# A place in DRAM for each batch's q and k halves, and another order of the two score streams in a pair step

**Profile.** How to read it: one execution, slowest core, us unless ns; L and a number is a source line. 1 busy time by engine, 2 the same in 40 slices (tenths; PEclk the granted TensorE clock), 3 DMA queues, 4 the chain that set the end, 5 groups by cost and what they waited for, 6 DMA issues and landing times.

```text
span 2224.2 us, 47763 instructions
## 1 busy us (share of the span) xinstructions
PE 1832.2 (82%) x15898; PEld 1346.6 (61%) x15898; DVE 1230.6 (55%) x3686; ACT 915.5 (41%) x1894; POOL 929.4 (42%) x889
## 2 busy tenths in 40 slices
PE   5947889898888854439999295999999899999997
PEld 5944566666556534427777294766666666666665
DVE  4866778888788743325554632445444544544442
ACT  4534556565566532113332112444444444433342
POOL 3841333333333320002222002566666666666655
PEclk9978999999999975559999555999999999999999
DMA  5614455555455521110000003233343333333312
GB/s 161 211 28 91 105 120 121 122 122 121 115 123 124 119 55 33 46 46 22 29 29 30 9 2 134 82 106 86 89 104 89 86 89 100 89 85 88 85 26 28
DMA packets 211856, 186.32 MB, mean 84 GB/s; under 512 B 157136, under 2 KB 192464, under 8 KB 205648
## 3 DMA queue, kind: packets, MB, share of 16 engines
q1 hardware_dynamic: 184912, 141.12, 23.7%
q0 software_dynamic: 26880, 44.36, 9.4%
HBM read 134.51 MB, written 50.44 MB: 83 GB/s over the span
## 4 chain that ended last, share of the span: by engine, by line
issue 31%; POOL 17%; DMA 16%; SPq 15%; PE 11%; DVE 4%; PEld 4%; ACT 2%; POOLq 1%; DVEq 0%; ACTq 0%; PEldq 0%
SPq L416 12%; POOL arena L566 6%; DMA q_halves<-arena 5%; DMA score_table<-arena 4%; DMA out<-hidden,arena 4%; POOL arena L592 4%; PEld psum L1487 4%; POOL out L601 3%; PE psum L1523 3%; SPq L447 2%; PE psum L1540 1%; POOL hidden L505 1%; POOL arena L510 1%; DMA arena<-k_halves 1%; ACT arena L637 1%
## 5 line engine op out<-in xcount | busy, mean ns | idle before, releaser
L566 POOL TENSOR_TENSOR arena<-arena 128x376 f16<-128x376 f32 x320 | 350.7, 1186 | 577.3 <-ACT arena L637 561.0
L1523 PE MATMUL psum<-arena,hidden 128*128 128x376 f16 x3072 | 504.1, 324 | 42.5 <-DVE arena L1192 41.6
L1523 PEld LDWEIGHTS psum<-arena,hidden 128*128 128x128 f16 x3072 | 296.8, 98 | 245.6 <-DVE arena L1192 62.9
L637 ACT ACTIVATE arena<-arena 128x376 f16<-128x376 f32 (+5 forms) x642 | 304.2, 476 | 120.0 <-POOL arena L549 60.4
L982 DVE CUSTOM_DVE_ANT_0 arena<-psum,constants 128x188 f32<-128x188 f32 x768 | 230.2, 349 | 143.6 <-PE psum L1257 142.6
L1192 DVE SCALAR_TENSOR_TENSOR arena<-psum,arena 128x376 f32<-128x376 f32 x256 | 140.3, 548 | 283.1 <-ACT arena L822 188.7
L822 ACT ACTIVATE arena<-psum 128x376 f32<-128x376 f32 x256 | 124.0, 484 | 402.0 <-PE psum L1523 396.3
L637 ACT ACTIVATE arena<-psum 128x188 f32<-128x188 f32 (+8 forms) x467 | 173.8, 400 | 255.8 <-PE psum L1409 46.4
L1540 PE MATMUL psum<-hidden,arena 128*128 128x256 f16 (+1 forms) x2304 | 256.7, 273 | 15.2 <-POOL arena L566 15.2
L1540 PEld LDWEIGHTS psum<-hidden,arena 128*128 128x128 f16 (+1 forms) x2304 | 229.0, 103 | 39.8 <-POOL arena L566 18.3
L527 POOL TENSOR_TENSOR arena<-arena 128x376 f16<-128x376 f32 x128 | 115.4, 902 | 213.0 <-ACT arena L637 210.4
(11 more groups left out here) (152 smaller groups left out, 2951.7 us busy)
## 6 DMA issues: line engine op xcount, KB each, us to landing
arena<-q_halves SPq DMA_DIRECT2D x384, 47.0 KB, 2.2
arena<-k_halves SPq DMA_DIRECT2D x384, 47.0 KB, 2.4
arena<-e_g SPq DMA_DIRECT2D x16, 1024.0 KB, 5.0
arena<-e_u SPq DMA_DIRECT2D x16, 1024.0 KB, 5.2
arena<-e_d SPq DMA_DIRECT2D x16, 1024.0 KB, 5.1
arena<-x_t SPq DMA_DIRECT2D x32, 376.0 KB, 3.4
weighed<-arena POOLq DMA_DIRECT2D x32, 376.0 KB, 4.0
token_table<-arena SPq DMA_DIRECT2D x8, 799.0 KB
```

Of the source, the lines that this page charges most:

```text
L566: nc.gpsimd.tensor_tensor(dst, f, hi, ALU.subtract).then_inc(ready, 1)
L637: return nc.scalar.activation(dst, src, ACT.Copy, scale=scale)
L1523: last = mm(bank[2 * (s % 2) + i][:, 0:CHUNK], w_, a, start=n == 0, stop=n == 5)
```

**Timings so far.**

| what | before |
|---|---|
| time, median of 3 | 2210.71 us |
| profiled execution | 2226.03 us |
| its span | 2224.2 us |
| PE busy | 1832.2 us (82%) |
| DVE busy | 1230.6 us (55%) |
| ACT busy | 915.5 us (41%) |
| between 400 and 600 us: PE / DVE / ACT / POOL busy | 175.8 / 163.5 / 119.7 / 75.5 us |
| between 400 and 600 us: granted TensorE clock, DMA share | 1.00, 0.53 |
| idle time of PE ahead of the score matmuls, ended by a read of the k halves, whole run | 36.1 us |
| mean time of one decay multiply (L990) / one maximum (L982) | 748 ns / 349 ns |

**Computes.**

```python
q = x @ W_q
latent_kv = (k + v) @ W_down_kv
k_rec = (latent_kv @ W_up_k).reshape(b, s, H, HD).transpose(0, 2, 1, 3)
v_rec = (latent_kv @ W_up_v).reshape(b, s, H, HD).transpose(0, 2, 1, 3)
scores = jnp.einsum('bhqd,bhkd->bhqk', qh, k_rec) / math.sqrt(d)
scores = scores * decay[None, None, :, :]
attn = jax.nn.softmax(scores, axis=-1)
out = jnp.einsum('bhqk,bhkd->bhqd', attn, v_rec)
return out @ W_o
```

**Modification.** Each batch gets its own place in DRAM for the halves of q and of k, so a write no longer has to wait for earlier reads. The write of q moves ahead of the reads of the inverse sums, the write of k from the start of the next batch's turn to the end of this one. A wait on `s_done` states that QD and KX are free. In a pair step TensorE now does `take_max`, `turned_scores`, `scores` instead of `scores`, `take_max`, `turned_scores`, and VectorE does `times_decay` ahead of `row_max`.

```diff
--- before.py
+++ after.py
@@ -96,7 +96,7 @@
           e_g, e_u, e_d, const, select, blank, value_rows, out):
     xtab = nc.dram_tensor("token_table", (T, ROW), F32)
     sctab = nc.dram_tensor("score_table", (E, T), F32)
-    q_dram, k_dram = ([nc.dram_tensor(f"{n}_halves{i}", (2, 2, 128, S), F16) for i in range(2)] for n in ("q", "k"))
+    q_dram, k_dram = (nc.dram_tensor(f"{n}_halves", (B, 2, 2, 128, S), F16) for n in ("q", "k"))
     o_dram = nc.dram_tensor("weighed", (4, 128, S), F32)
     r_dram = nc.dram_tensor("inverse_sums", (NH, S), F32)
     ctx = ExitStack()
@@ -402,10 +402,10 @@
                         sp.dma_start(v, value_rows if i == 6 else blank).then_inc(blanks_in, 16)
             meet(sp)
 
-            def rows(dram, h2, low):
-                return dram[low, :, :, :].rearrange("c (a h d) n -> h d (c a) n", h=2, d=HD)[h2]
-
-            def read(blocks, dense, dram, lows, par, landed):
+            def rows(dram, c, h2, low):
+                return dram[c, low, :, :, :].rearrange("c (a h d) n -> h d (c a) n", h=2, d=HD)[h2]
+
+            def read(blocks, dense, dram, c, lows, par, landed):
                 for h2 in range(2):
                     for r in range(3):
                         p = h2 * KR + r * HD
@@ -413,46 +413,49 @@
                             dst = blocks[par][p:p + HD, :].rearrange("p (a n) -> p a n", n=CW)[:, :, h2 * HS:h2 * HS + S]
                         else:
                             dst = dense[par][p:p + HD, :].rearrange("p (a n) -> p a n", n=S)
-                        sp.dma_start(dst, rows(dram[par], h2, lows[r])).then_inc(landed[par], 16)
+                        sp.dma_start(dst, rows(dram, c, h2, lows[r])).then_inc(landed[par], 16)
+
+            def write(dram, c, halves, low_ready, landed):
+                if valid(c):
+                    sp.wait_ge(low_ready, c + 1)
+                    hold(sp)
+                    sp.dma_start(dram[c, :, :, :, :].rearrange("l c p n -> p (l c) n"), halves.rearrange("p (m n) -> p m n", m=4)).then_inc(landed, 16)
 
             def spread_halves(b, par):
                 c = b + 2
                 if valid(c):
-                    sp.wait_ge(kl_ready, c + 1)
-                    sp.dma_start(k_dram[par][:, :, :, :].rearrange("l c p n -> p (l c) n"), KS2.rearrange("p (m n) -> p m n", m=4)).then_inc(k_out, 16)
                     if isinstance(c, int) and c < 2:
                         sp.wait_ge(blanks_in, 16 * 9)
                     sp.wait_ge(q_out, 16 * c + 16)
-                    read(QD, None, q_dram, (0, 1, 0), par, s_in)
+                    hold(sp)
+                    at_least(sp, s_done, HP * (c - 1))
+                    hold(sp)
+                    read(QD, None, q_dram, c, (0, 1, 0), par, s_in)
                     sp.wait_ge(k_out, 16 * c + 16)
-                    read(None, KX, k_dram, (0, 0, 1), par, s_in)
+                    hold(sp)
+                    read(None, KX, k_dram, c, (0, 0, 1), par, s_in)
                 if valid(b + 1):
                     at_least(sp, st_done, HP * b)
                     hold(sp)
-                    read(None, QX, q_dram, (0, 1, 0), 1 - par, st_in)
+                    read(None, QX, q_dram, b + 1, (0, 1, 0), 1 - par, st_in)
                 c = b - 1
                 if valid(c):
                     sp.wait_ge(sums_inverse, c + 1)
                     hold(sp)
                     sp.dma_start(r_dram[:, :].rearrange("h (q n) -> (h q) n", q=4), RS[0:64, :]).then_inc(rs_out, 16)
                 if valid(b + 1):
-                    read(KD, None, k_dram, (0, 0, 1), 1 - par, st_in)
-                c = b - 1
+                    read(KD, None, k_dram, b + 1, (0, 0, 1), 1 - par, st_in)
+                write(q_dram, b + 3, QS, ql_ready, q_out)
                 if valid(c):
                     sp.wait_ge(rs_out, 16 * c + 16)
+                    hold(sp)
                     at_least(sp, on_ready, c)
                     hold(sp)
                     heads = r_dram[:, :].rearrange("(j g) n -> g j n", g=4)
                     for g in range(4):
                         sp.dma_start(RD[64 * (g % 2):64 * (g % 2) + 64, g // 2 * S:(g // 2 + 1) * S],
                                      heads[g].unsqueeze(1).broadcast_to((4, HD, S))).then_inc(rd_in, 16)
-                c = b + 3
-                if valid(c):
-                    if not isinstance(c, int) or c >= 2:
-                        sp.wait_ge(st_in[1 - par], 96 * c - 96 * (1 - par))
-                        hold(sp)
-                    sp.wait_ge(ql_ready, c + 1)
-                    sp.dma_start(q_dram[1 - par][:, :, :, :].rearrange("l c p n -> p (l c) n"), QS.rearrange("p (m n) -> p m n", m=4)).then_inc(q_out, 16)
+                write(k_dram, b + 3, KS2, kl_ready, k_out)
             batches(sp, spread_halves)
             meet(sp)
 
@@ -991,8 +994,8 @@
 
             def batch(b, par):
                 for j in range(HP):
+                    times_decay(b, j)
                     row_max(b, par, j)
-                    times_decay(b, j)
                     if j == 0:
                         x_norm(b + 3)
                     elif j == 3:
@@ -1376,9 +1379,9 @@
 
             def batch(b, par):
                 for j in range(HP):
-                    scores(b, par, j)
                     take_max(b, par, j)
                     turned_scores(b, par, j)
+                    scores(b, par, j)
                     weigh(b, par, j)
                     job(b, par, j)
```

**Outcome.** The edit cost 0.69% of the run time.

The changed kernel takes 2228.98 us (median of 5 runs, 2214.87 to 2236.66) against 2210.71 us (2209.63 to 2215.05, 5 runs) for the kernel before. The ratio worked out from all these runs is 1.0069, 95% interval 1.0044 to 1.0093: it is slower by 0.7%, not faster by 2% (the two medians alone differ by 18.3 us, 0.8%). The profiled execution took 2233.88 us, its span is 2232.0 us (before: 2226.03 and 2224.2 us). The profiled execution of the kernel before is itself 15 us above that kernel's median, so the two traces differ by 7.8 us only and show less than half of the loss.

What follows compares the result with a forecast made beforehand. TensorE, busy 175.8 of 200 us in the attention stage, was taken to set most of the pace. 1.1 + 0.3 + 0.1 = 1.5 us a batch, times 30, less a little, gave 43 us: 2168 us, range 2140 to 2196.

Steps and rivals of the forecast that it cites:

- the k stall goes: Attention stage, TensorE before a batch's first scores: k reads land some 2.5 us earlier, ending a 1.1 to 1.5 us wait.
- SyncE reaches the inverse sums earlier, so the division comes earlier: ScalarE's 1.8 us a batch wait for GpSimd's division shrinks, and TensorE's 0.45 us behind ScalarE; counted as 0.3 us.
- TensorE gets the k stall back as time: Attention stage: TensorE's wait for the k halves, once in each batch, becomes a gain of 1.1 us a batch.
- the two small waits of TensorE: Per batch, before the first scores for the k halves and behind ScalarE; gains counted as 1.1 and 0.3 us.
- the new order costs nothing, or gives 0.1 us a batch: Pair step: maximum matmul waits less, VectorE's first work comes 0.24 us later; counted 0 to 0.3 us, 0.1 in the sum.
- The rival that the prediction named: Pair step: VectorE starts behind two matmul triples, 0.24 us times 8 steps times 30 batches; 2225 us, chance of slower 0.05.

**Why the prediction was wrong.**

The prediction said that each batch of 20.0 us (the median batch is 19.6) held a stall of TensorE for the halves of k, 1.1 us of it recoverable, that 0.3 us more would come from an earlier division, and that nothing else would take their place: 1.5 us a batch, 43 us in all, 2168 us. Measured were 2228.98 us against 2210.71 us, slower by 0.7%.

**Main cause: a second loop already held the kernel.** A batch's division (GpSimd) is followed by ScalarE's high half of the attention output and the copies behind it, TensorE's transposes and the pair steps behind them, VectorE's reciprocal of the softmax sums at its fixed place in those steps, the store and read of the inverses through DRAM, and the next division. Before the change TensorE already stood ahead of the transposes for this loop in 6 of the ten batches between 400 and 600 us, 4.5 us in all; with the k stall gone it stood there in all ten, 11.6 us. When the inverse sums were read back for the first batch only, which cuts this loop, the changed kernel went to 2181.82 us against 2205.97 us for the kernel before, ratio 0.9896. That is the number that shows it. This kernel also issued 2.2 us less a batch on SyncE, but SyncE had time to spare in the changed kernel: it stood 67.9 us for the reciprocal between 210 and 720 us.

**Step that held: the k stall goes.** TensorE's idle time for the k halves fell from 25.3 us to nothing that is listed between 210 and 720 us. With only the DRAM places and the order of SyncE's work changed it fell to 0.5 us. But the forecast gave the new order of the pair step no part in it, and that order by itself also took the wait from 36.1 to 6.7 us in the whole run. The forecast also read 4.06 us, the time from q's write to its landing, as time that SyncE stands; SyncE stood 70.8 us for that landing in 24 times between 210 and 720 us, 2.9 us each.

**Step that failed: SyncE reaches the inverse sums earlier, so the division comes earlier.** ScalarE's wait for the division was forecast to shrink from 1.8 us a batch; it grew to 3.2 us. The step took SyncE for the one that set the time of the store. A freed SyncE only stood at VectorE's reciprocal instead, 67.9 us between 210 and 720 us. Reciprocal to division takes 9.73 us before and 9.94 us after: 0.77 us saved ahead of the store, 0.84 us added behind it by the q write that was moved there. The forecast had put no price on the q write at this place.

**Step that failed: TensorE gets the k stall back as time.** Between 210 and 720 us TensorE's idle time ahead of the transposes rose from 12.0 to 33.9 us, which is 22 of the 25 us that left. The forecast had added the two small waits of TensorE as if they were independent. With ScalarE's high half of the output moved one pair step later, the changed kernel fell to 0.9939 of the kernel before (0.992 to 0.9958), while the same edit without the change gave 0.9994 (0.9982 to 1.0006). So, by an estimate from these two ratios, the change is worth about 0.55% once the other loop is relaxed (0.9939 / 0.9994 = 0.9945, two chips, each against its own kernel before), some 12 us and not 43.

**Step that failed: the new order costs nothing, or gives 0.1 us a batch.** Alone it made the kernel slower, ratio 1.0019 (1.0006 to 1.0032). The turned scores now come right behind the maxima and wait for an exponential: in the changed kernel 11.9 us of idle time between 210 and 720 us against 0.4. The rival that the prediction named, VectorE getting its first work of a step 0.24 us later in each of eight steps, gave 2225 us, near the measured 2228.98 us. That nearness is mostly luck: the delay does not add up over the steps (from the DMA of the softmax sums, in step 2, to the end of the reciprocal, behind step 4, it is 5.24 us in place of 5.14), but it does show at two places of a batch. TensorE waits 6.8 us for VectorE's adding of the output ahead of the projections (0.5 before), 0.27 us a batch, and stands 9.2 us ahead of the products with the values (3.1 before). For the second the profile names no releaser; in the one batch looked at, VectorE's work on the maxima (from 508.74 us, 0.71 us long), for which TensorE's program waits there, ends just before TensorE goes on at 509.54 us.

**Why slower and not just equal.** TensorE's idle time between 210 and 720 us, by what it stands ahead of, in us:

| ahead of | before | DRAM part alone | order alone | both |
|---|---|---|---|---|
| scores | 34.0 | 9.2 | 4.8 | 3.5 |
| maxima | 11.3 | 11.8 | 4.3 | 4.3 |
| turned scores | 0.4 | 6.1 | 18.9 | 11.9 |
| transposes | 12.0 | 30.0 | 22.2 | 33.9 |
| projections of q and k | 0.5 | 0.5 | 6.8 | 6.8 |
| products with the values | 3.1 | 3.2 | 9.5 | 9.2 |
| sum | 61.3 | 60.8 | 66.5 | 69.6 |

The DRAM part alone only exchanges the k stall for the second loop's; the new order brings waits for ScalarE's exponential and for VectorE on top, and with both the stall ahead of the transposes is at its longest. The 8.3 us more of idle time are about the 7.8 us by which the two traces differ. The timed ratios were 1.0024 (1.0012 to 1.0035) for the DRAM part alone and 1.0019 (1.0006 to 1.0032) for the order alone, together about 0.4 of the 0.7%; by the width of the intervals the rest may be noise.

TensorE's clock may also play a part; no run isolated it. The five timed runs of the changed kernel spread over 22 us, from 2214.87 us at a mean granted clock of 0.907 to 2236.66 us at 0.894. In its trace the granted clock between 250 and 340 us was 0.91, against 0.96 before, and the four batches there took 86.9 us in place of 80.4. In the later stretch single batches of about 20.7 us stand among ones of 19.3. One of them has the transposes at 456 us; TensorE's timeline of the changed kernel:

```profile
456.34 0.88 PE L1347 MATMUL psum<-constants,arena 94*128 94x94 f32 x4 [1.92 <-ACT arena L640]
457.02 0.68 PE L1274 MATMUL psum<-arena 128*128 128x188 f16 x3
457.49 0.68 PE L1285 MATMUL psum<-arena 96*128 96x188 f16 x3
```

Three matmuls took 0.68 us here in place of 0.41: the lower of the two clock levels, 1.2 GHz against 2.4, after a stall of 1.92 us. The Trainium skill, "TensorE: Matmul & The Clock Gate", section "HAM oscillation — how this bites in real kernels", describes a kernel in which waits for DMA between short runs of matmuls make TensorE start each run at the low clock; this trace agrees for some batches only, since the ten stalls between 400 and 600 us, 11.6 us in all, left the mean clock of that stretch at 0.99. Over 210 to 800 us the mean clock is 0.98 before and 0.97 after, so the clock alone does not carry the difference.

**What to carry to other kernels.**

In a software pipeline, follow each result that comes back round, from one batch to the same point of the next, and ask at each joint whether the next step was waiting for it. The legs of such a loop always add up to the batch; a loop has room only where something arrives before it is wanted. If a second loop makes the busiest engine wait in most batches (here in 6 of ten, 4.5 us), removing the larger stall beside it hands its time to the second one. Judge a freed issuing queue by what it will stand at next (here the reciprocal), and put nothing that can wait, such as a 188 KB write, between a store and its read back. An in-order engine that takes a late result ahead of urgent copies ties its own loop to all others; here moving that one wait a step later turned the change from a loss into a gain, and was worth nothing without it.

**What the runs showed of the hardware.**

The order of two independent groups of matmuls moved a DMA wait without touching a DMA: with the scores last in the pair step, the wait for the k halves fell from 36.1 to 6.7 us in the whole run. The small round trip through DRAM costs little less than a large one: the store of 11.8 KB lands 2.9 us after its issue, where the write of q, 188 KB, lands after 3.1 us in the changed kernel and 4.3 us in the one before. From the first of four reads of 47 KB to the division that needs them pass 5.2 us, of which 2.2 us are issuing. The Trainium skill, "DMA: Bandwidth & Descriptors", section "Anatomy of one DMA — SWDGE (gpsimd) path", gives about 2.0 us as fixed cost of a DMA on GpSimd's path; GpSimd's own 11.8 KB transfer of the sums landed in 2.3 us here, 0.3 us above that.
